# Two heads of q and k side by side in TensorE's rows, and GpSimd's root ahead of its weight split

### What does this kernel compute?

```python
# x: (8, 512, 128), 16 heads of 8 dimensions
x = x + attn_a(layernorm(x))     # with a relative position bias
x = x + ffn(layernorm(x))        # 8 experts, the top 2 of each token, and a shared one
x = x + attn_b(layernorm(x))     # no position bias
x = x + ffn(layernorm(x))

def attn(x):                     # both attentions are causal
    q, k, v = heads(x @ Wq + bq), heads(x @ Wk + bk), heads(x @ Wv + bv)
    sim = q @ k.T + bias * SCALE          # attn_a; attn_b: (q @ k.T) * SCALE
    sim = where(key > query, -inf, sim)
    return (softmax(sim) @ v).reshape(b, n, d) @ Wo + bo
```

### Which lines change?

Six terms of one head now take 48 of 64 rows, with the rows of its maximum behind them, and a second head lies in the other 64 rows: q and k tiles hold 8 pairs in place of 16 heads, and two matmuls, one for each half of the rows, go to two different banks. The fills of a pair alternate over the same three banks. The terms are laid out when the parts are stored, one store for each term, so that a half is loaded with two transfers for q and two for k. Head j of the new order is head 8 * (j % 2) + j // 2 of the old one; the rows of the output weight are given in that order. Eight buffers hold the probabilities in place of seven. On GpSimd, the split of the third weight of the step before comes behind the root.

```diff
-QRUNS = [(0, 0, 3), (1, 0, 2), (2, 0, 1)]
-KRUNS = [(0, 1, 3), (0, 1, 2), (0, 0, 1)]
-HALF_DMAS = len(QRUNS + KRUNS) + 1
-MROW = 96
+QPARTS = [0, 0, 0, 1, 1, 2]
+KPARTS = [0, 1, 2, 0, 1, 0]
+TERMS = len(QPARTS)
+ROWG = P // 2
+HALF_DMAS = 3 * 2
+MROW = TERMS * HD
+PAIRS = H // 2
+HP = PAIRS // 2
+
+
+def head_at(j):
+
+    return PAIRS * (j % 2) + j // 2
...
-NPB = 7
-
-PBUF = [0, 1, 2, 3, 4, 5, 6, 0, 1, 2, 3, 4, 5, 6, 2, 3]
-PFREE = {0: -2, 1: -1, 2: 0, 7: 1, 11: 2, 14: 3}
+NPB = 8
...
-        qs = [c.sb(f"qs{i}", [P, H, SEQ], BF16) for i in range(2)]
-        ks = [c.sb(f"ks{i}", [P, H, SEQ], BF16) for i in range(2)]
+        qs = [c.sb(f"qs{i}", [P, PAIRS, SEQ], BF16) for i in range(2)]
+        ks = [c.sb(f"ks{i}", [P, PAIRS, SEQ], BF16) for i in range(2)]
...
+            def store_parts(m, par, which, part):
+
+                sp.wait_ge(s[f"part_{'qk'[which]}"], m * 3 + part + 1)
+                for t, used in enumerate((QPARTS, KPARTS)[which]):
+                    if used == part:
+                        into = scratch[par, which, t].rearrange("d h n -> h d n")
+                        sp.dma_start(into, qkp[which][:, part]).then_inc(s[f"{'qk'[which]}_written"], 16)
+
             def load_half(m, par, half):
 
-                heads = slice(HH * half, HH * (half + 1))
-                for which, (dst, runs) in enumerate(((qs[par], QRUNS), (ks[par], KRUNS))):
-
-                    sp.wait_ge(s[f"{'qk'[which]}_written"], (m + 1) * 48)
-                    t = 0
-                    for first, stride, count in runs:
-                        of = scratch[par, which, first:first + (count if stride else 1), :, heads, :]
-                        if not stride:
-                            of = of.broadcast_to([count, HD, HH, SEQ])
-                        of = of.rearrange("t d h n -> t d (h n)")
-                        sp.dma_start(dst[HD * t:HD * (t + count), heads, :], of).then_inc(s[f"half{half}_loaded{par}"], 16)
-                        t += count
+                pairs = slice(HP * half, HP * (half + 1))
+                for which, dst in enumerate((qs[par], ks[par])):
+
+                    sp.wait_ge(s[f"{'qk'[which]}_written"], (m + 1) * 16 * TERMS)
+                    for g in range(2):
+                        heads = slice(PAIRS * g + HP * half, PAIRS * g + HP * (half + 1))
+                        of = scratch[par, which, :, :, heads, :].rearrange("t d p n -> (t d) (p n)")
+                        sp.dma_start(dst[ROWG * g:ROWG * g + TERMS * HD, pairs, :], of).then_inc(s[f"half{half}_loaded{par}"], 16)
+
...
-                if whole is not None and 1 <= like < NB - 1:
+                if whole is not None and like == NB - 2:
...
 
                         nc.gpsimd.memset(qs[0][:].bitcast(F32), 0.0).then_inc(s["q_set"], 1)
+                    if whole is not None and 1 <= like:
+                        split_weights(b * SPLITS - 1)
                     if like <= -1:
...
-            def rows(n, par, h):
-
-                if h % HH == 0:
-
-                    pe.wait_ge(s[f"half{h // HH}_loaded{par}"], (n - par) * (HALF_DMAS * 8) + HALF_DMAS * 16)
-                for i, held in enumerate(ROWBANKS):
-
-                    if not (isinstance(n, int) and n == 0 and h == 0):
-                        pe.wait_ge(s["row_read"], n * (3 * H) + 3 * (h - 1) + i + 1)
-                    for blk, col, width in held:
-                        ins = nc.tensor.matmul(row_ps[i][:, col:col + width], qs[par][:, h, P * blk:P * (blk + 1)],
-                                               ks[par][:, h, 0:width], start=True, stop=True)
-                    ins.then_inc(s["row_full"], 1)
-
-            def cols(b, par, h):
-
-                if h % HH == 0:
-
-                    pe.wait_ge(s["m_loaded"], b * 32 + (h // HH + 1) * 16)
-                for i, held in enumerate(COLBANKS):
-
-                    if not (isinstance(b, int) and b == 0 and h == 0):
-                        pe.wait_ge(s["exp_done"], b * (3 * H) + 3 * (h - 1) + i + 1)
-                    for n, (blk, col, width) in enumerate(held):
-                        nc.tensor.matmul(col_ps[i][:, col:col + width], ks[par][:, h, P * blk:P * (blk + 1)],
-                                         qs[par][:, h, P * blk:P * blk + width],
-                                         start=(n == 0), stop=False, skip_group_check=True)
-                    for blk, col, width in held:
-                        for bias, wide in tables.key_parts(h, width):
-                            ins = nc.tensor.matmul(col_ps[i][:, col:col + wide], identb[:], bias, start=False,
+            def rows(n, par, p, i):
+
+                if p % HP == 0 and i == 0:
+
+                    pe.wait_ge(s[f"half{p // HP}_loaded{par}"], (n - par) * (HALF_DMAS * 8) + HALF_DMAS * 16)
+                if not (isinstance(n, int) and n == 0 and p == 0 and i == 0):
+                    pe.wait_ge(s["row_read"], n * (3 * H) + 6 * p + 2 * i - 1)
+                last = len(ROWBANKS[i]) - 1
+                for x, (blk, col, width) in enumerate(ROWBANKS[i]):
+                    for g in range(2):
+                        at = slice(ROWG * g, ROWG * (g + 1))
+                        ins = nc.tensor.matmul(row_ps[(2 * i + g) % 3][:, col:col + width], qs[par][at, p, P * blk:P * (blk + 1)],
+                                               ks[par][at, p, 0:width], start=True, stop=True)
+                        if x == last:
+                            ins.then_inc(s["row_full"], 1)
+
+            def cols(b, par, p, i):
+
+                if p % HP == 0 and i == 0:
+
+                    pe.wait_ge(s["m_loaded"], b * 64 + (p // HP + 1) * 32)
+                if not (isinstance(b, int) and b == 0 and p == 0 and i == 0):
+                    pe.wait_ge(s["exp_done"], b * (3 * H) + 6 * p + 2 * i - 1)
+                for x, (blk, col, width) in enumerate(COLBANKS[i]):
+                    for g in range(2):
+                        at = slice(ROWG * g, ROWG * (g + 1))
+                        nc.tensor.matmul(col_ps[(2 * i + g) % 3][:, col:col + width], ks[par][at, p, P * blk:P * (blk + 1)],
+                                         qs[par][at, p, P * blk:P * blk + width],
+                                         start=(x == 0), stop=False, skip_group_check=True)
+                for g in range(2):
+                    for blk, col, width in COLBANKS[i]:
+                        for bias, wide in tables.key_parts(PAIRS * g + p, width):
+                            ins = nc.tensor.matmul(col_ps[(2 * i + g) % 3][:, col:col + wide], identb[:], bias, start=False,
                                                    stop=True, skip_group_check=True)
                     ins.then_inc(s["col_full"], 1)
...
-                for h in range(H):
-                    if 0 <= like < NB:
-                        cols(b, par, h)
-                    if 0 <= like + 1 < NB:
-                        rows(b + 1, 1 - par, h)
-                    if h == 0 and 0 <= like - 1 < NB:
+                for p in range(PAIRS):
+                    for i in range(3):
+                        if 0 <= like < NB:
+                            cols(b, par, p, i)
+                        if 0 <= like + 1 < NB:
+                            rows(b + 1, 1 - par, p, i)
+                    if p == 0 and 0 <= like - 1 < NB:
                         values(b - 1, 1 - par, 3)
-                    if h in (4, 8, 12) and 0 <= like < NB:
-                        values(b, par, h // 4 - 1)
-                    for u, number in work_uses(like, base, h):
-                        use(u, number, b, par)
-                    if like == -2 and h == 2:
-                        tables.look_up(pe)
+                    if p in (2, 4, 6) and 0 <= like < NB:
+                        values(b, par, p // 2 - 1)
+                    for h in (2 * p, 2 * p + 1):
+                        for u, number in work_uses(like, base, h):
+                            use(u, number, b, par)
+                        if like == -2 and h == 2:
+                            tables.look_up(pe)
...
-            def probabilities(b, h):
-                if h in PFREE and not (isinstance(b, int) and b * NGRP + PFREE[h] <= 0):
-                    act.wait_ge(s["pv_done"], b * NGRP + PFREE[h])
-                for i in range(3):
-                    act.wait_ge(s["col_full"], b * (3 * H) + 3 * h + i + 1)
+            def probabilities(b, p):
+                if p % 2 == 0 and not (isinstance(b, int) and b * NGRP + p // 2 - 1 <= 0):
+                    act.wait_ge(s["pv_done"], b * NGRP + p // 2 - 1)
+                for f in range(6):
+                    i, h = f // 2, 2 * p + f % 2
+                    act.wait_ge(s["col_full"], b * (3 * H) + 6 * p + f + 1)
                     width = sum(x[2] for x in COLBANKS[i])
-                    nc.scalar.activation(prob[PBUF[h]][:, SEQ * i:SEQ * i + width], col_ps[i][:, 0:width],
```

(58 more changed lines are left out.)

2 lines of the change are left out of this document (1 added, 1 removed).

### What did one profiled run look like?

The page is one execution under the profiler, slowest core; times in us unless marked ns, Lnnn a source line. Parts: engine busy times, 40 slices in busy tenths (PEclk is TensorE's granted clock), DMA queues, the critical chain, the costliest instruction groups (busy, mean ns, idle before and its releaser), DMA issues. The chain is left out here.

```text
span 1697.8 us, 29362 instructions
## 1 busy us (share of the span) xinstructions
PE 1241.4 (73%) x8698; PEld 840.4 (50%) x8806; DVE 1096.1 (65%) x3541; ACT 829.3 (49%) x1646; POOL 564.8 (33%) x658
## 2 busy tenths in 40 slices
PE   1549778877999484799823579888899643899970
PEld 0226445545565473688611235444455442788760
DVE  4647656656771667576537688877876356676772
ACT  1126445544556274676611256655666403676750
POOL 4101211211100542776146451110110254776076
PEclk9869889989999597899965789999999855999985
DMA  4713223223210201588714231212220112788322
GB/s 107 115 40 95 66 67 106 65 80 94 79 54 3 62 13 50 149 243 221 178 53 99 61 84 47 55 37 50 59 60 5 44 32 66 195 258 217 127 68 76
DMA packets 104819, 152.02 MB, mean 90 GB/s; under 512 B 24790, under 2 KB 78614, under 8 KB 101398
## 3 DMA queue, kind: packets, MB, share of 16 engines
q1 hardware_dynamic: 94684, 129.76, 27.7%
q0 software_dynamic: 9984, 20.47, 6.6%
HBM read 108.38 MB, written 41.80 MB: 88 GB/s over the span
## 5 line engine op out<-in xcount | busy, mean ns | idle before, releaser
L785 DVE CUSTOM_DVE_ANT_0 a_row_ps<-a_row_ps,a_rowbias 128x512 f32<-128x512 f32 (+3 forms) x512 | 234.9, 521 | 84.5 <-remote 46.4
L785 DVE CUSTOM_DVE_ANT_0 m_row_ps<-m_row_ps,m_rowmask 128x512 f32<-128x512 f32 (+3 forms) x512 | 234.6, 522 | 60.0 <-PE m_row_ps L562 36.5
L679 ACT ACTIVATE a_prob<-a_col_ps 128x512 f32<-128x512 f32 (+1 forms) x384 | 177.6, 527 | 89.3 <-PE a_col_ps L581 89.1
L679 ACT ACTIVATE m_prob<-m_col_ps 128x512 f32<-128x512 f32 (+1 forms) x384 | 174.3, 533 | 70.4 <-PE m_col_ps L581 70.1
L562 PE MATMUL a_row_ps<-a_ks,a_qs 128*128 128x384 bf16 (+3 forms) x488 | 107.9, 324 | 91.2 <-DVE a_rowmax L785 68.7
L562 PE MATMUL m_row_ps<-m_ks,m_qs 128*128 128x384 bf16 (+3 forms) x496 | 119.4, 323 | 69.7 <-DVE m_rowmax L785 43.6
L1545 DVE TENSOR_TENSOR f_hl<-f_hid,f_hh 128x512 fp32r<-128x512 f32 x124 | 88.0, 732 | 71.7 <-ACT f_hh L1358 70.1
L576 PE MATMUL a_col_ps<-a_qs,a_ks 128*128 128x256 bf16 (+3 forms) x475 | 119.5, 296 | 20.1 <-DMA a_qs<-maxima 20.0
L581 PE MATMUL a_col_ps<-a_keyhigh,identb 128*128 128x240 bf16 (+1 forms) x512 | 123.1, 255 | 8.4 <-issue 5.8
L576 PE MATMUL m_col_ps<-m_qs,m_ks 128*128 128x384 bf16 (+3 forms) x481 | 110.8, 305 | 19.3 <-DMA m_qs<-maxima 17.4
L562 PEld LDWEIGHTS a_row_ps<-a_ks,a_qs 128*128 128x128 bf16 x512 | 47.2, 101 | 144.8 <-DVE a_rowmax L785 105.8
(11 more groups left out here) (381 smaller groups left out, 3162.3 us busy)
## 6 DMA issues: line engine op xcount, KB each, us to landing
f_w<-w_halves SPq DMA_DIRECT2D x46, 512.0 KB, 5.2
g_w<-w_halves SPq DMA_DIRECT2D x46, 512.0 KB, 5.0
w_halves<-a_pair SPq DMA_DIRECT2D x18, 512.0 KB, 3.9
qk_parts<-a_qkp SPq DMA_DIRECT2D x48, 128.0 KB, 2.3
qk_parts<-m_qkp SPq DMA_DIRECT2D x48, 128.0 KB, 2.3
y_rows<-f_yrow SPq DMA_DIRECT2D x23, 256.0 KB, 4.9
y_rows<-g_yrow SPq DMA_DIRECT2D x23, 256.0 KB, 5.0
a_pair<-in_whole SPq DMA_DIRECT2D x18, 256.0 KB, 2.6
```

Source lines behind the costliest of these rows:

```text
L679: nc.scalar.activation(prob[PBUF[h]][:, SEQ * i:SEQ * i + width], col_ps[i][:, 0:width], ACT.Exp).then_inc(s["exp_done"], 1)
L785: ins = nc.vector.tensor_tensor_reduce(row_ps[i][:, col:col + width], row_ps[i][:, col:col + width], bias, 1.0, MASK, ALU.add, ALU.max, ro ...
```

### How long did it take before?

| | |
|---|---|
| median of 3 runs (range) | 1703.04 us (1701.33 to 1708.47) |
| the profiled execution, its span | 1699.57 us, 1697.8 us |
| share of the span busy: TensorE, VectorE, ScalarE, GpSimd | 73%, 65%, 49%, 33% |
| matmuls of `cols`, first and last start, first attention | 110.1 and 544.9 us |
| the same, second attention | 956.8 and 1334.2 us |
| start of the root's first operation (L490) in three steps running | 177.95, 238.98, 300.75 us |
| 200 to 240 us (first attention): TensorE, VectorE, ScalarE busy; granted clock | 30.83, 23.97, 19.43 us; 0.96 |
| 1120 to 1160 us (second attention): the same | 36.56, 34.23, 27.23 us; 0.96 |
| stores to qk_parts, first attention | 48 of 128 KB, median 2.3 us from issue to landing |

### Did it help?

The edit cost 9.7% of the run time.

The kernel after took 1870.29 us (median of 4 runs, 1865.85 to 1873.78), the kernel before 1704.87 us beside it: ratio 1.0969, 95% interval 1.0929 to 1.1008. It is 9.7% slower. The profiled execution took 1865.85 us, its span is 1864.1 us.

What follows compares the result with a forecast made beforehand. VectorE's reads were taken as the largest group, 234.9 us in each attention stage, with TensorE nearly as loaded. From 1703 us, 40 for the root and 18 and 8 for pairing came off: 1637 us, range 1598 to 1680.

Steps and rivals of the forecast that it cites:

- With the root first: GpSimd's root ahead of the weight split: VectorE's five waits for it shrink from 9.3 to 1.4 us each, about 40 us.
- The pairs overlap at three quarters of the ideal, and half of that is gained: Two heads side by side on TensorE in both attentions; half the saving counted: 18 us in the first, 8 us in the second.
- some 5 us of each step leave TensorE: Score matmuls of the first attention: pairing at three quarters of the ideal takes some 5 us off TensorE in each step.
- The way to slower that was named: Score banks: no overlap, VectorE waits for each refill, 135 us over 14 steps, about 1798 us; slower had chance 0.07.
- The store traffic: SyncE queue: twice as many stores of q and k parts cost time that is off the path, so nothing in the sum.

### Why was the prediction wrong?

The prediction was 1637 us (1598 to 1680), faster; the measured time is 1870.29 us, slower. Two steps failed. The sum put at nothing that small works come two at a time behind a pair, which cost 195 us; and it gave the pairs a gain of 26 us, where even without that cost they lose 25 us.

**The main cause, which the sum left out.** In the kernel before, each head of TensorE's, ScalarE's and VectorE's lists was followed by at most one small work (a turn, a product for q, k or v, the projection), and v's product had a head's fills between itself and the turn of its result. With a pair as the unit, two works come in a row on one shared bank, and v's product, in three of its four parts of a batch, is followed at once by the copy and the turn that need it. Each engine's list is in order, so they stand still: ScalarE's waits for the turn of the maxima rose from 20.6 to 38.7 us in the first attention, and VectorE's for the turn of the output rose from 6 to 26 in the first attention (30.8 to 85.6 us) and from 7 to 26 in the second (27.4 to 114.2 us). The number that shows the cause: with the same pairs, banks and layout, and only the works spread over the thirds of a pair, the kernel took 1675.34 us, 195 us less, and these waits fell to 20.9, 34.4 and 35.6 us. With no pairs at all, but the works put behind every second head, the kernel with the root moved first went from 1650.29 to 1788.52 us, 138 us more. What the two works in a row cost and what v's product right ahead of its turn was not separated.

**"With the root first", 40 us.** The direction held, and the size was low. Moved alone it took the kernel from 1709.09 to 1650.29 us, 59 us. The five waits, 46.5 us, were counted, less 1.4 us for each; no wait for the root is left between 120 and 492 us. That the granted clock of the first attention rose with it, from 0.94 to 0.99, was not counted.

**The pairs overlap at three quarters of the ideal, and half of that is gained: 26 us.** The overlap is real: two matmuls of 64 rows and 512 columns are done in 0.39 us, where one of 128 rows took 0.38 us, and the matmuls for the maxima of the first attention fell from 107.9 to 73.8 us. What failed is the step "some 5 us of each step leave TensorE", 40 us over eight batches. (It doesn't follow from its own numbers either: two groups of 107.9 us over eight batches are 27 us a batch, and three quarters of the ideal would take 9 to 10 us off.) With the works spread, TensorE's busy time in the first attention is 355.9 us, after 366.9 us with the root alone moved, 1.4 us a batch; in the second it is 327.0 after 326.1 us. The step counted no price for going to and fro between 64 and 128 rows. The bias, the turns and v's product keep 128 rows, and at each change of size the next matmul starts 0.10 us later: 0.32 us behind a score matmul of 512 columns in place of 0.22, and 0.20 us behind the bias's in place of 0.10. The gap ahead of the weight load is wider, 0.20 to 0.23 us, but part of it is time in which the load would have been hidden. The first attention has some 470 changes in the kernel after and 590 with the works spread; at 0.10 us these are, by an estimate, 47 and 59 us. With the heads one after the other in the new layout, scores over 64 rows took 1741.29 us and scores over 128 rows (those of two heads added, exponential of zero) 1611.62 us. The Trainium skill, page "TensorEngine Tiling (Array Packing)", section "Tiling Modes", says that a change of the tiling mode drains TensorE, while another tile of the same mode does not. The trace agrees: the gap of 0.20 to 0.23 us stands ahead of score and bias loads where the size changes, and not between two of one size. Net of all this, the pairs with works spread are 25 us slower than the kernel with the root alone, where 26 us of gain had been forecast.

**The way to slower that was named.** One bank in hand and no overlap were to cost 135 us and give 1798 us. The time did end on that side, but not by that way. The pairs overlap, and in the kernel with the works spread, where each reader has still one bank in hand and TensorE's weight loads wait 39.2 us for VectorE and 34.4 us for ScalarE (27.0 and 2.3 us unpaired), the time is 1675.34 us. The 25 us net are a loss of 18 us in the first attention and 35 us in the second, less 27 us that the new layout gains ahead of the first and between the two. How the loss divides between the changes of size, the one bank and the lower clock of the second attention (0.88 after 0.98) was not separated.

**The clock.** The prediction had no term for it. In the second attention the granted clock fell to 0.76 (0.97 before), a mixture of its two levels, 1.2 and 2.4 GHz, and v's product alone went from 75.5 us busy in the first attention to 118.1 us in the second. That goes with the second attention's 147 us; the first lost 31 us, having gained 53 from the root. Where the clock stayed at 0.99, in the first attention, stacking the works cost 65 us with pairs (401 to 466 us) and 61 us without (382 to 443 us): so much it costs at one clock, by the waits. In the second it cost 114 us with pairs (409 to 524 us, clock from 0.88 to 0.76) and 74 us without (374 to 448 us, clock from 0.98 to 0.95). How those 114 us divide between the wait and the clock that fell with it was not separated.

**The store traffic.** The step that twice as many stores are off the path held. In the kernel after, only the first matmul for the maxima of each attention waits long for its keys, 16.3 and 16.8 us, less than the 20.5 and 24.1 us before. The layout even gains: with it, the heads one after the other and 64 rows, the first score matmul for the exponentials starts at 92.1 us, where it starts at 109.6 us with the root alone moved, and the stretch between the attentions is 393.6 us in place of 415.1 us. The prediction had no term for that.

### What carries over to other kernels?

When the unit of a loop grows, look at what stood between its parts: the small works that used one shared bank, and the distance between a producer and the in-order consumer of its result, were worth more here than the busy time that the larger unit saves. A saving on TensorE by smaller tiles has to be set against each change of tile size among its matmuls: count them per unit before pairing, at the distance of matmul starts and not at the gap ahead of the weight load. And read in which of two changes made at once the gain lies: here one of them alone, the order of two GpSimd operations, gave 3.5%.

### What was not expected of the hardware?

- The change between 64 and 128 rows puts the next matmul off by 0.10 us each time, in either direction, at a granted clock of 0.99, while the gap ahead of its weight load reads 0.20 to 0.23 us; a row of four 64-row matmuls of one head (0.71 us) is as fast as of 128 rows (0.71 us).
- In the second attention the granted clock was lower in all four kernels whose score matmuls take 64 rows: 0.76 in the kernel after, 0.88 with the works spread, 0.88 with the heads one after the other and 0.82 with the bias over 64 rows too, although TensorE was busy for 421 of 432 us in the third and 387 of 421 us in the fourth. The four with 128 rows had 0.95 to 0.98 there, even with TensorE busy for 343 of 448 us (works stacked, no pairs). A high busy share in the profile did not go with a high clock here. In the first attention all eight but the kernel before (0.94) had 0.97 or 0.99. No run isolates the cause.
